# Row maxima of a causal attention: the mask added on VectorE instead of by a matmul

## The chip, the cores and the metric

The kernel runs on one core of a Trainium2 chip. The metric is device time in microseconds (us). The engines are TensorE (PE; its weight loads are listed apart as PEld), VectorE (DVE), ScalarE (ACT), GpSimd (POOL) and SyncE (SP, which issues most DMAs). Each works through its own instructions in order, and semaphores order them between engines. SBUF is the working memory, with 128 partitions; PSUM holds the results of matmuls in 8 banks of 512 fp32 columns.

## What is computed

The reference is a two-layer transformer on x of shape (2, 1024, 256). Each layer is an attention and a mixture of experts, both with a layer norm modulated by a conditioning vector. Layer 0 is a causal softmax attention with 16 heads of 16 channels and rotary embedding, then 8 experts of which each token takes 2. Layer 1 is a causal attention with squared scores and no softmax, then four expert layers of 16 experts, 8 taken. What matters here is the softmax of layer 0:

```python
scores = jnp.einsum('bhqd,bhkd->bhqk', Q, K) / scale
causal = jnp.tril(jnp.ones((S, S), dtype=bool))
scores = jnp.where(causal, scores, jnp.float32(-jnp.inf))
attn = jax.nn.softmax(scores, axis=-1)
out = jnp.einsum('bhqk,bhkd->bhqd', attn, V)
```

## The kernel before

The program is written engine by engine, each engine's instructions in an order set by hand. Work runs over units (layer L, batch b). A unit of attention has a projection over 8 tiles of 128 tokens (`project`) and then `attend`, which runs over the list `STEPS[L]`. The 16 heads form 4 groups (g) of 4 heads (j); two heads share a "pair" of rows in `Q`, and the keys stand in `K[0]` (KA) and `K[1]` (KB).

The softmax subtracts a row's maximum. The scores are made twice. First, with query tile i on the partitions, for the maxima: `max_products` on PE multiplies the query tile with the keys 0 to (i+1)·128, in one chunk of up to 512 columns, or in two (`max_chunks`: widths 128, 256, 384, 512, 384+256, 512+256, 512+384 and 512+512 for i = 0 to 7). Then `maxima` on VectorE reduces each chunk into a column of `MP` (line 1244). The last chunk of a query tile holds the block on the diagonal, where keys after the query have to be left out: PE adds -1e30 there, with a second matmul into the last 128 columns that multiplies `MQB` (the mask, bf16) with the identity `IDB` (line 1654). A group thus has 32 such blocks in 48 chunks, and the kernel 256 in 384 chunks.

The maxima of a group are merged (step "msc"), transposed by PE ("ms"), written to DRAM and read back as rows of `Q`, so that the second product, transposed with keys on the partitions (step "st", line 1730), has the maximum already subtracted. ScalarE takes its exponential (line 969), GpSimd zeroes what lies above the diagonal (line 769), and "pv" multiplies with V (line 1743).

The maxima of group 0 are interleaved with the projection (`early_maxes`), on PSUM banks 1 and 5 in turn. Of those of groups 1 to 3, the first 13 steps (`COVER`), along with the merge of group 0, stand ahead of the first score step and use the six banks 6, 7, 0, 1, 2 and 3 in turn; the rest alternates with score steps, one max step behind each, on banks 6 and 7 alone. A max product waits until VectorE has reduced what its bank held (`max_red`), VectorE waits for the product (`max_mm`). Within a group the query tiles come in the order 1, 5, 0, 4, 3, 7, 2, 6. Layer 1 has no maxima.

Of the kernel before, what the change touches and what calls it, by code (L numbers as in the profile page):

```python
# [5 lines left out]
F32 = mybir.dt.float32  # L6
F32R = mybir.dt.float32r
BF16 = mybir.dt.bfloat16
U32 = mybir.dt.uint32
I32 = mybir.dt.int32  # L10
ALU = mybir.AluOpType
ACT = mybir.ActivationFunctionType
AX_X = mybir.AxisListType.X

P = 128
# [25 lines left out]
BIG = 3.0e38  # L41
# [5 lines left out]
C_THR, C_SLOT, C_SC, C_BE, C_MQ, C_W = 640, 648, 672, 673, 801, 929  # L47
# [16 lines left out]
def adaln_kernel(nc, x, cT0, wmod0, wqkv0, bqkv0, wo0, bo0, wg, w1, w3, w2,  # L64
                 cT1, wmod1, wqkv1, wo1, gamma, beta, gw1, ew1, consts, out):
    ctx = ExitStack()
    with ctx:
# [3 lines left out]
        def tally(name):  # L71
            return Tally(sem(name))

        def sb(name, shape, dt, scope=ctx):
            return scope.enter_context(nc.sbuf_tensor(name, shape, dt))

        PS = ctx.enter_context(nc.psum_tensor("PS", [P, 8, 512], F32))
# [5 lines left out]

        X = sb("X", [P, T, D], F32)
        CST = sb("CST", [P, C_W], F32)
        IDB = sb("IDB", [P, P], BF16)
        MQB = sb("MQB", [P, P], BF16)
        BE = sb("BE", [P, P], F32R)
        CS = sb("CS", [P, 2, KC, B], F32)
        CB = sb("CB", [P, KC, B, P], F32)  # L90
# [5 lines left out]
        ident = CST[:, C_ID:C_ID + P]  # L96
# [3 lines left out]
        Q = sb("Q", [P, HN // 2, S], F32R, sa)  # L100
# [14 lines left out]
        MP = sb("MP", [P, 4, TB, 2], F32, sa)  # L115
# [121 lines left out]
        cvt = sem("cvt")  # L237
# [34 lines left out]
        max_mm = tally("max_mm")  # L272
        max_red = tally("max_red")
# [189 lines left out]
        bank, bank_free, last_reader = {}, {}, {}  # L463
# [10 lines left out]
        for L, b in UNITS:  # L474
# [3 lines left out]
            for s in range(TB + 4):  # L478
                for part in range(2):
                    for st in early_maxes(L, s, part):  # L480
                        for c in range(len(max_chunks(st[2]))):
                            key = (L, b) + st + (c,)
# [5 lines left out]
            for st in STEPS[L]:  # L488
                key = (L, b) + st
# [612 lines left out]
        def _(dve):  # L1102
# [7 lines left out]
            dve.memset(BOZ[:, :].bitcast(F32), 0.0).then_inc(cvt, 1)  # L1110
            dve.memset(MP[:, :, :, :], -BIG).then_inc(cvt, 1)
            dve.wait_ge(loaded, 48)
            dve.tensor_copy(IDB[:, :], ident).then_inc(cvt, 1)
            dve.tensor_copy(MQB[:, :], CST[:, C_MQ:C_MQ + P]).then_inc(cvt, 1)
            dve.tensor_copy(BE[:, :], CST[:, C_BE:C_BE + P]).then_inc(cvt, 1)
            dve.wait_ge(silu_c, 1)

# [120 lines left out]
            def maxima(L, b, st):  # L1238

                _, g, i, j = st  # L1240
                for c, (c0, w) in enumerate(max_chunks(i)):
                    key = (L, b) + st + (c,)
                    max_mm.wait(dve, key)
                    dve.tensor_reduce(MP[:, j, i, c:c + 1], PS[:, bank[key], 0:w], AX_X, ALU.max).then_inc(max_red.sem, 1)  # L1244
                return key

            def project(L, b):
# [91 lines left out]
            for t in range(T):  # L1339
                last = dve.bn_stats(STAT[:, t, :], X[:, t, :])  # L1340
            link(last)
            for t in range(T):
                last = dve.bn_aggr(MV[:, t, :], STAT[:, t, :])
# [29 lines left out]
            for t in range(T):  # L1373
                last = dve.max(T8[:, t, :], LG[:, t, 0:E0])
# [6 lines left out]
            for t in range(T):  # L1381
                dve.match_replace(RP[:, t, :], R2[:, t, :], LG[:, t, :], -BIG)
                last = dve.match_replace(RP1[:, t, :], R1[:, t, :], LG[:, t, :], -BIG)
# [220 lines left out]
        def _(pe):  # L1604
# [37 lines left out]
            def max_products(L, b, st):  # L1642

                _, g, i, j = st
                pair, keys = 2 * g + j // 2, K[j % 2]
                for c, (c0, w) in enumerate(max_chunks(i)):
                    free((L, b) + st + (c,))
                    to = bank[(L, b) + st + (c,)]
                    last = c0 + w == (i + 1) * P
                    ins = pe.matmul(PS[:, to, 0:w], Q[:, pair, i * P:(i + 1) * P], keys[:, pair, c0:c0 + w],  # L1650
                                    start=True, stop=not last, skip_group_check=True)
                    if last:

                        ins = pe.matmul(PS[:, to, w - P:w], IDB[:, :], MQB[:, :], start=False, stop=True,  # L1654
                                        skip_group_check=True)
                    ins.then_inc(max_mm.sem, 1)

            def project(L, b):
                use = ("A", L, b)
# [126 lines left out]
            for s in range(T + 1):  # L1786
                if s < T:
                    normalised_transposes(("F", 0), s, HF[:, s, :])
                if s:
                    t = s - 1  # L1790
                    ht_hi.wait(pe, (("F", 0), t))
                    for k in range(KC):
                        ins = pe.matmul(PS[:, 6, t * E0:(t + 1) * E0], HG[:, t % 2, k, :], WG[:, k, :],
                                        start=k == 0, stop=k == KC - 1)
# [213 lines left out]
```

## Time and profile before

| what | value |
|---|---|
| time, median of 3 runs | 2229.58 us (2228.79 to 2229.98) |
| the profiled execution | 2228.1 us |
| its span, first to last instruction | 2226.7 us |
| mean granted TensorE clock | 0.924 of full speed |
| PE busy | 1880.4 us (84%) |
| PEld busy | 1396.1 us (63%) |
| VectorE busy | 1326.3 us (60%) |
| ScalarE busy | 671.4 us (30%) |
| GpSimd busy | 616.9 us (28%) |

The profile is one execution, taken by the hardware profiler. Attention of layer 0 fills about the first 535 us: batch 0 until about 280, batch 1 after it; then come the experts of layer 0, layer 1's attention, and from about 1440 us its four expert layers. Times of matmuls are modelled and overlap: the next matmul starts long before the one ahead is shown to end. A group of instructions is shown with its count, its busy time and the mean of one; "idle before" is the time its engine stood, with the engine, tile and line that it waited for. A granted clock of 1.00 is 2.4 GHz, 0.50 is 1.2 GHz.

### The profile page before, as it was taken

The page shows a single profiled execution, that of the slowest core. Times are in us where ns is not written, and L with a number is a line of the kernel's source. Part 1 is how long each engine was busy: PE and PEld are TensorE (multiplying, and loading weights), DVE is VectorE, ACT ScalarE, POOL GpSimd, SP SyncE. Part 2 cuts the span into 40 slices and gives each one's busy share as a digit, 9 for nine tenths or more (in the row PEclk, how much of TensorE's full clock was granted, in tenths as well). Part 3 has the DMA queues.
Part 4 walks back from the last instruction along what each step waited for, and adds up shares of the span by engine and source line. Part 5 has one row for each costly group of instructions (what it writes and reads, how often), then busy time and mean ns, then how long its engine had stood idle before and what let it go on. Part 6 is the DMA issues. An engine that isn't in the chain of part 4 may idle for free.

```text
span 2226.7 us, 30621 instructions
## 1 busy us (share of the span) xinstructions
PE 1880.4 (84%) x9990; PEld 1396.1 (63%) x9990; DVE 1326.3 (60%) x3168; ACT 671.4 (30%) x1215; POOL 616.9 (28%) x928
## 2 busy tenths in 40 slices
PE   4799878997169999961788788699999999999998
PEld 3554465445158899951534544478878877887886
DVE  7776267645523333346655645676676666667667
ACT  2445543564222222224654555310010011001000
POOL 5212351224645545025333433311101001010100
PEclk8889997997579999985899989799999999999999
DMA  4000000001233322121000000100000000000001
GB/s 172 1 3 2 2 1 2 3 3 64 97 98 94 115 82 81 32 81 43 1 1 1 1 1 1 53 20 28 19 20 29 19 19 20 29 19 20 29 9 38
DMA packets 49526, 75.19 MB, mean 34 GB/s; under 512 B 5780, under 2 KB 39318, under 8 KB 49400
## 3 DMA queue, kind: packets, MB, share of 16 engines
q1 hardware_dynamic: 42632, 45.88, 6.4%
q0 software_dynamic: 6768, 27.66, 3.9%
q8 instruction: 75, 1.23, 0.2%
q14 instruction: 51, 0.42, 0.1%
HBM read 56.74 MB, written 16.78 MB: 33 GB/s over the span
## 4 chain that ended last, share of the span: by engine, by line
PE 70%; DVE 15%; ACT 6%; issue 4%; POOL 3%; DMA 1%; DVEq 0%; SPq 0%; POOLq 0%; ACTq 0%
PE PS L1613 46%; PE PS L1743 6%; PE PS L1730 6%; PE PS L1650 4%; DVE MP L1244 3%; ACT PR L969 2%; PE PS L1701 2%; POOL slot_in L810 1%; PE PS L1837 1%; DVE AC L1546 1%; ACT KA L941 1%; PE PS L1624 1%; DMA ON<-slot_out,IX 1%; PE PS L1634 1%; PE PS L1654 1%
## 5 line engine op out<-in xcount | busy, mean ns | idle before, releaser
L1546 DVE SCALAR_TENSOR_TENSOR AC<-PS,WP,AC 128x256 f32<-128x256 f32 x896 | 392.7, 479 | 204.4 <-PE PS L1613 199.2
L1613 PE MATMUL PS<-EH,XH 128*128 128x512 f32 x1024 | 410.3, 401 | 0.3
L1613 PE MATMUL PS<-EH,XL 128*128 128x512 f32 x1024 | 404.8, 395 | 0.0
L1613 PE MATMUL PS<-EL,XH 128*128 128x512 f32 x1024 | 404.6, 395 | 0.0
L969 ACT ACTIVATE PR<-PS 128x1024 f32<-128x1024 f32 (+4 forms) x448 | 269.4, 655 | 233.6 <-PE PS L1730 231.5
L769 POOL TENSOR_SCALAR_AFFINE_SELECT PR<-PR 128x128 f32<-128x128 f32 x512 | 147.2, 292 | 393.4 <-ACT PR L969 321.1
L857 POOL TENSOR_TENSOR EL<-ER,EH 128x1024 fp32r<-128x1024 f32 x32 | 77.3, 2416 | 638.6 <-ACT EH L1066 638.6
L1244 DVE TENSOR_REDUCE MP<-PS 128x1 f32<-128x512 f32 (+3 forms) x384 | 198.1, 552 | 75.1 <-PE PS L1654 50.1
L1613 PEld LDWEIGHTS PS<-EH,XH 128*128 128x128 f32 x1024 | 193.3, 189 | 45.2 <-DVE AC L1546 2.1
L1613 PEld LDWEIGHTS PS<-EH,XL 128*128 128x128 f32 x1024 | 193.2, 189 | 45.0
L1613 PEld LDWEIGHTS PS<-EL,XH 128*128 128x128 f32 x1024 | 193.5, 189 | 41.8
L1066 ACT ACTIVATE EH<-ER 128x1024 fp32r<-128x1024 f32 x32 | 34.0, 1061 | 535.1 <-PE PS L1613 535.1
L1613 PE MATMUL PS<-WB,XTH 128*128 x624 | 183.0, 374 | 2.1 <-DVE XTL L1441 1.1
L1743 PE MATMUL PS<-PR,V 128*17 128x512 f32 (+3 forms) x1536 | 148.8, 490 | 1.5 <-POOL PR L769 1.5
L1730 PE MATMUL PS<-Q,KA 128*128 128x512 f32 (+3 forms) x384 | 131.5, 400 | 16.6 <-DVE PR L1302 10.6
L1730 PE MATMUL PS<-Q,KB 128*128 128x512 f32 (+3 forms) x384 | 128.4, 389 | 15.4 <-ACT PR L969 8.1
L1613 PEld LDWEIGHTS PS<-WB,XTH 128*128 128x128 f32 x624 | 113.9, 189 | 17.5 <-issue 2.7
L1730 PEld LDWEIGHTS PS<-Q,KA 128*128 128x128 f32 x384 | 67.2, 195 | 85.7 <-ACT PR L969 46.4
L1613 PE MATMUL PS<-WB,XTL 128*128 x312 | 114.9, 368 | 0.0
L1613 PE MATMUL PS<-WB,HH 128*128 x546 | 104.6, 292 | 6.7 <-issue 5.1
L1450 DVE TENSOR_TENSOR GG<-PS,SI 128x512 f32<-128x512 f32 x78 | 48.7, 625 | 100.9 <-PE PS L1613 100.9
L1701 PE MATMUL PS<-CST,PR 128*128 128x128 f32 x512 | 83.6, 319 | 23.6 <-POOL PR L757 15.0
(281 smaller groups left out, 3028.7 us busy)
## 6 DMA issues: line engine op xcount, KB each, us to landing
ER<-in_ew SPq DMA_DIRECT2D x64, 256.0 KB, 2.8
R<-in_w POOLq DMA_DIRECT2D x14, 896.0 KB, 5.1
RW<-in_w POOLq DMA_DIRECT2D x7, 896.0 KB, 5.7
XT<-slot_in SPq DMA_DIRECT2D x39, 128.0 KB, 2.2
slot_out<-YO SPq DMA_DIRECT2D x39, 128.0 KB, 1.7
slot_in<-OT SPq DMA_DIRECT2D x19, 256.0 KB, 7.3
X<-in_x SPq DMA_DIRECT2D x1, 2048.0 KB, 11.5
out_x<-OUT_T SPq DMA_DIRECT2D x16, 128.0 KB, 1.7
```

Of the source, the lines that this page charges most:

```text
L769: pool.affine_select(out=diag, in_=diag, compare_op=ALU.is_ge, fill=0.0, base=0, pattern=[[1, P]], channel_multiplier=-1).then_inc(p_mask. ...
L857: pool.tensor_tensor(EL[:, par, :, :, :], ER[:, par, :, :, :], EH[:, par, :, :, :].bitcast(F32), ALU.subtract).then_inc(er_lo, 1)
L969: act.activation(PR[:, k % 2, j, k * P:S], src, ACT.Exp if L == 0 else ACT.Square, scale=1.0 if L else 0.25).then_inc(p_act.sem, 1)
L1066: act.activation(EH[:, par, :, :, :], ER[:, par, :, :, :], ACT.Copy).then_inc(er_hi, 1)
L1244: dve.tensor_reduce(MP[:, j, i, c:c + 1], PS[:, bank[key], 0:w], AX_X, ALU.max).then_inc(max_red.sem, 1)
L1450: dve.tensor_tensor(GG[:, c0:c0 + w], PS[:, 2 * h + 1, 0:w], SI[:, c0:c0 + w], ALU.mult).then_inc(up_gate, 1)
L1546: dve.scalar_tensor_tensor(out=acc, in0=PS[:, 2 + t % 4, e * D:(e + 1) * D], scalar=weights[:, t, e:e + 1], in1=acc, op0=ALU.mult, op1=ALU ...
L1613: ins = pe.matmul(out_, a, w, start=first and n == 0, stop=last and n == len(pairs) - 1, skip_group_check=True)
L1650: ins = pe.matmul(PS[:, to, 0:w], Q[:, pair, i * P:(i + 1) * P], keys[:, pair, c0:c0 + w], start=True, stop=not last, skip_group_check=True)
L1701: ins = pe.transpose(PS[:, 6 + h, a * P:(a + 1) * P], src[t % 2][:, 2 * pair:2 * pair + 2, :].rearrange("p h c -> p (h c)"), ident)
L1730: ins = pe.matmul(PS[:, to, lo - 512 * c:512], keys[:, pair, k * P:(k + 1) * P], Q[:, pair, lo:hi], start=True, stop=True)
L1743: ins = pe.matmul(PS[32 * j:32 * j + HD + 1, 4 + c, lo - 512 * c:512], V[:, k, 4 * g + j, :], PR[:, k % 2, j, lo:hi], start=k == 0, stop=k ...
```

## The change

The mask leaves PE. `IDB` and `MQB` are dropped, and a table `CAUSAL` of 512 columns takes their place: zeros, and in the last 128 columns the mask in fp32. For a chunk with a diagonal block VectorE runs one operation, `tensor_tensor_reduce`, which adds the last w columns of `CAUSAL` to the w columns of scores in PSUM, writes the sum back to PSUM in place, and puts the maximum of the sums into `MP`. A chunk without a diagonal block keeps the plain reduction.

```diff
-        IDB = sb("IDB", [P, P], BF16)
-        MQB = sb("MQB", [P, P], BF16)
+        CAUSAL = sb("CAUSAL", [P, 512], F32)
...
-            dve.tensor_copy(IDB[:, :], ident).then_inc(cvt, 1)
-            dve.tensor_copy(MQB[:, :], CST[:, C_MQ:C_MQ + P]).then_inc(cvt, 1)
+            dve.memset(CAUSAL[:, 0:512 - P], 0.0).then_inc(cvt, 1)
+            dve.tensor_copy(CAUSAL[:, 512 - P:512], CST[:, C_MQ:C_MQ + P]).then_inc(cvt, 1)
...
-                    dve.tensor_reduce(MP[:, j, i, c:c + 1], PS[:, bank[key], 0:w], AX_X, ALU.max).then_inc(max_red.sem, 1)
+                    if c0 + w < (i + 1) * P:
+                        dve.tensor_reduce(MP[:, j, i, c:c + 1], PS[:, bank[key], 0:w], AX_X, ALU.max).then_inc(max_red.sem, 1)
+                        continue
+                    dve.tensor_tensor_reduce(PS[:, bank[key], 0:w], PS[:, bank[key], 0:w],
+                                             CAUSAL[:, 512 - w:512], 1.0, -BIG, ALU.add, ALU.max,
+                                             MP[:, j, i, c:c + 1]).then_inc(max_red.sem, 1)
...
-                    last = c0 + w == (i + 1) * P
-                    ins = pe.matmul(PS[:, to, 0:w], Q[:, pair, i * P:(i + 1) * P], keys[:, pair, c0:c0 + w],
-                                    start=True, stop=not last, skip_group_check=True)
-                    if last:
-
-                        ins = pe.matmul(PS[:, to, w - P:w], IDB[:, :], MQB[:, :], start=False, stop=True,
-                                        skip_group_check=True)
-                    ins.then_inc(max_mm.sem, 1)
+                    pe.matmul(PS[:, to, 0:w], Q[:, pair, i * P:(i + 1) * P], keys[:, pair, c0:c0 + w],
+                              start=True, stop=True).then_inc(max_mm.sem, 1)
```

On PE, where the last max steps of the cover end and the first score steps begin (a product PS<-KB,Q or PS<-KA,Q is for the maxima, PS<-MQB,IDB is the mask, PS<-Q,KA and PS<-Q,KB are scores), before:

```order
L1654 MATMUL PS<-MQB,IDB 128x128
L1730 MATMUL PS<-Q,KA 128x512 x2
L1650 MATMUL PS<-KB,Q 128x512 x2
L1654 MATMUL PS<-MQB,IDB 128x128
L1730 MATMUL PS<-Q,KB 128x512 x2
L1650 MATMUL PS<-KB,Q 128x384
L1654 MATMUL PS<-MQB,IDB 128x128
L1730 MATMUL PS<-Q,KA 128x512 x2
```

and after:

```order
L1728 MATMUL PS<-Q,KA 128x512 x2
L1653 MATMUL PS<-KB,Q 128x512 x2
L1728 MATMUL PS<-Q,KB 128x512 x2
L1653 MATMUL PS<-KB,Q 128x384
L1728 MATMUL PS<-Q,KA 128x512 x2
```

The mask products are gone and the rest keeps its order; a score product now follows the max product itself. On VectorE, at the merge of group 0 and the max steps around it, before:

```order
L1244 TENSOR_REDUCE MP<-PS 128x1 x8
L1277 TENSOR_REDUCE MX<-MP 128x32
L1278 TENSOR_SCALAR MX<-MX 128x32
L1279 CAST MS<-MX 128x4x8
L1280 TENSOR_TENSOR MS<-MX,MS 128x4x8
L1244 TENSOR_REDUCE MP<-PS 128x1 x3
```

and after (ISA with CAUSAL is the new operation):

```order
L1244 TENSOR_REDUCE MP<-PS 128x1
L1246 ISA PS,MP<-PS,CAUSAL 128x512
L1246 ISA MP 128x1
L1281 TENSOR_REDUCE MX<-MP 128x32
L1282 TENSOR_SCALAR MX<-MX 128x32
L1283 CAST MS<-MX 128x4x8
L1284 TENSOR_TENSOR MS<-MX,MS 128x4x8
L1246 ISA PS,MP<-PS,CAUSAL 128x256
L1246 ISA MP 128x1
L1244 TENSOR_REDUCE MP<-PS 128x1
L1246 ISA PS,MP<-PS,CAUSAL 128x256
L1246 ISA MP 128x1
```

Each diagonal block is now two instructions on VectorE, the operation and one that writes a single column of `MP`; chunks without a diagonal block are as before.

## Rows read from the trace of the kernel before

**Rows 1.** The page, the chain that ended last: by engine, then by line.

```profile
PE 70%; DVE 15%; ACT 6%; issue 4%; POOL 3%; DMA 1%; DVEq 0%; SPq 0%; POOLq 0%; ACTq 0%
PE PS L1613 46%; PE PS L1743 6%; PE PS L1730 6%; PE PS L1650 4%; DVE MP L1244 3%; ACT PR L969 2%; PE PS L1701 2%; POOL slot_in L810 1%; PE PS L1837 1%; DVE AC L1546 1%; ACT KA L941 1%; PE PS L1624 1%; DMA ON<-slot_out,IX 1%; PE PS L1634 1%; PE PS L1654 1%
```

**Rows 2.** Busy time by stretch; columns: stretch, its length, engines, PE clock, DMA, GB/s.

```profile
52.00:93.00 41.00, 32.94 (x209) 26.00 (x209) 31.51 (x65) 19.90 (x41) 15.28 (x21) 1.00 0.00 1
...
113.00:129.00 16.00, 15.00 (x53) 8.75 (x52) 14.90 (x34) 2.07 (x3) 0.29 (x1) 0.66 0.02 4
132.00:230.00 98.00, 93.19 (x576) 47.85 (x578) 65.33 (x133) 52.15 (x80) 22.88 (x79) 1.00 0.01 2
```

**Rows 3.** Waits in 52 to 113 us: who for whom, us in total, times, longest.

```profile
PE PS L1650 <- DVE MP L1244: 5.2, 8, 2.1
```

**Rows 4.** Waits in 132 to 230 us.

```profile
DVE MP L1244 <- PE PS L1654: 24.4, 26, 2.1
PEld PS L1650 <- DVE MP L1244: 23.0, 59, 0.8
...
DVE MP L1244 <- PE PS L1650: 4.6, 15, 0.8
...
PE PS L1650 <- DVE MP L1244: 1.5, 5, 0.4
```

**Rows 5.** Lines 1654 and 1244 in 132 to 230 us: count, ns min/median/max, forms.

```profile
L1654 PE MATMUL PS<-MQB,IDB x78: 228/230/234, 131.8 to 227.7; 128*128 128x128 bf16 x78
...
L1244 DVE TENSOR_REDUCE MP<-PS x117: 290/557/693, 132.1 to 228.1; 128x1 f32<-128x512 f32 x49, 128x1 f32<-128x384 f32 x30, 128x1 f32<-128x256 f32 x28, 128x1 f32<-128x128 f32 x10
```

**Rows 6.** Groups by shape: count, busy us, mean ns, idle before and releasers.

```profile
L1244 DVE TENSOR_REDUCE MP<-PS 128x1 f32<-128x512 f32 x160 | 107.6, 688 | 47.1 <-PE PS L1654 31.9 <-PE PS L1650 11.8
...
L1654 PE MATMUL PS<-MQB,IDB 128*128 128x128 bf16 x256 | 61.9, 243 | 0.0
...
L1450 DVE TENSOR_TENSOR GG<-PS,SI 128x512 f32<-128x512 f32 x39 | 27.0, 692 | 45.3 <-PE PS L1613 45.3
...
L1244 DVE TENSOR_REDUCE MP<-PS 128x1 f32<-128x128 f32 x32 | 8.8, 285 | 2.9 <-PE PS L1654 2.6
```

**Rows 7.** Timeline of PE: start us, duration us, instruction, [idle before].

```profile
53.12 0.39 PE L1613 MATMUL PS<-WL,HTH 128*128 128x512 f32 x1
53.35 0.39 PE L1613 MATMUL PS<-WH,HTL 128*128 128x512 f32 x1
...
145.66 0.51 PE L1650 MATMUL PS<-KB,Q 128*128 128x512 f32 x1
...
146.00 0.23 PE L1654 MATMUL PS<-MQB,IDB 128*128 128x128 bf16 x1
...
146.04 0.48 PE L1730 MATMUL PS<-Q,KA 128*128 128x512 f32 x1
```

**Rows 8.** Timeline of VectorE, operations of several kinds.

```profile
20.85 1.17 DVE L1343 BATCH_NORM_AGGREGATE MV<-STAT 128x2 f32<-128x6 f32 x16
...
35.80 0.42 DVE L1144 SCALAR_TENSOR_TENSOR MOD<-GT 128x256 f32<-128x256 f32 x1
...
75.34 0.68 DVE L1215 TENSOR_TENSOR PR<-PS,CST 128x512 f32<-128x512 f32 x1
75.94 0.75 DVE L1219 TENSOR_TENSOR PR<-PS,CST 128x256 f32<-128x256 f32 x2
...
117.54 0.18 DVE L1278 TENSOR_SCALAR MX<-MX 128x32 f32<-128x32 f32 x1
```

**Rows 9.** Timeline of VectorE in the projection of batch 0.

```profile
73.80 0.42 DVE L1203 TENSOR_TENSOR HTL<-PS,HTH 128x256 fp32r<-128x256 f32 x1 [0.94 <-ACT HTH L907]
...
110.83 1.29 DVE L1244 TENSOR_REDUCE MP<-PS 128x1 f32<-128x512 f32 x2 [0.90 <-PE PS L1650]
```

**Rows 10.** Timeline of VectorE at the start.

```profile
4.85 3.47 DVE L1113 CAST IDB<-CST 128x128 bf16<-128x128 f32 x1 [0.84 <-DMA CS<-in_cT]
...
8.44 7.16 DVE L1120 COPY CB<-CS 128x512 f32<-128x512 f32 x1
```

## The prediction

> **What bounds the kernel now.** Start with the chain that ended last: TensorE (PE) carries 70% of it, VectorE 15%, and the maxima of layer 0 alone (MP, L1244) 3% against 4% for their products (L1650) [rows 1]. So the change trades work between the two engines that end things last, and shares of busy time over the span would not tell who gains. That has to be read stage by stage. Each of the two batches passes through three stretches that hold maxima; the rows are of batch 0, and batch 1 repeats the pattern.
>
> - **A, 52 to 113 us:** projection, with the 32 blocks of group 0 put in early. Neither PE nor VectorE is full (33 and 32 of 41 us in its first part) [rows 2]. PE itself stands 5.2 us for maxima [rows 3].
> - **B, 113 to 129 us:** the 13 steps of cover before the first scores. VectorE is busy 14.9 of 16 us; the PE clock is granted at 0.66, partly at its lower level of 1.2 GHz [rows 2]. VectorE sets the pace.
> - **C, 132 to 230 us:** a max step between two score steps. PE is busy 93.2 of 98 us, VectorE 65.3 [rows 2]. PE looks like the bound, but its weight loads for the maxima's products wait for a bank that VectorE has to free 59 times (23.0 us), although the matmuls themselves stand for it only 5 times (1.5 us); VectorE waits for a product 41 times (24.4 + 4.6 us) [rows 4]. The two engines pass two banks (6 and 7) back and forth, and either can be late.
>
> There are 256 mask products [rows 6], 128 a batch. They fall 32, 18 and 78 into A, B and C: 78 is counted [rows 5], 32 is the 8 x 4 blocks of group 0, and 18 is what remains.
>
> **What is removed.** The mask product takes little time itself, and delays what follows. Matmuls of 512 columns with their weights loaded ahead step every 0.23 us and show 0.39 each. A max product begins at 145.66 and shows 0.51, so its columns flow from 0.12 later, 145.78, to 146.01, and there (146.00) the mask product starts. The score product behind starts at 146.04 and shows 0.48, so it flows from 0.09 later, 146.13 [rows 7]. So one mask product costs PE 0.12 us where nothing else is waited for: 128 x 0.12 = 15.4 us a batch as the most that PE could give back. VectorE also gets its block earlier, since the mask product ended at 146.23 and the plain product at 146.17: by 0.06 us.
>
> **What is added.** VectorE's plain maximum takes 688 ns for 512 columns and 285 for 128; a two-input operation from PSUM and SBUF takes 692 at 512 [rows 6]. So the operation itself should cost about 5 ns more. No row shows one that writes its result back to PSUM, and none shows the second instruction that the new operation needs, which puts the running maximum into MP. That one is bounded by small operations. Back to back, 16 of them take 1.17 us in all, a step of 0.07. One that waits for its predecessor takes 0.18 (117.54), and the large operation ahead would also lose the 0.08 by which the next one overlaps it now (75.34 + 0.68 against 75.94) [rows 8]. That gives 0.07 to 0.27 us a block (less than 0.07 is excluded: it is an instruction more, on an operation that is not shorter). I take 0.08, the low end plus the 5 ns and a little, because a read of one column behind 128 to 512 columns goes through the same engine in order, as the 16 small operations did.
>
> The Trainium skill speaks against this: VectorE: DVE Perf Modes, The DRAIN you can't avoid, says that after every operation the next does not start until the pipeline is empty. By that rule the step would be 0.69 and not 0.60 for two 512-column operations, and the read would cost as in the first rival below. The trace's start at 75.94 disagrees with it for operations without an accumulator; for the read no row decides.
>
> **The sum for one batch.**
> - A: with 1 to 4 blocks of 128 to 512 columns in one chunk (16 blocks), PE goes from one product to the next and VectorE still has 0.94 us spare in the step at 73 us [rows 9], which hides 4 x 0.08. Gain 16 x 0.12 = 1.9 us. In the later 16 blocks VectorE frees a bank, waits for the next product (0.90 us at 110.83) and goes on [rows 9]; the longer block falls into that wait and PE's gain into PE's own wait for banks. Zero. If that cover is gone, 16 x 0.08 = 1.3 us.
> - B: VectorE has no idle time to hide in, and PE's gain ends in its wait for banks: 18 x 0.08 = +1.4 us.
> - C: there are 117 maxima, so as many products [rows 5], and 59 of these found their bank late [rows 4]: PE's gain lands for the other half, 78 x 0.5 x 0.12 = -4.7 us. The other 39 blocks pay VectorE's 0.08, less 0.06 in the 35% (41 of 117) where VectorE stood waiting: 39 x (0.08 - 0.02) = +2.3 us. Half of that is taken, since the late weight load lies under the matmul ahead in most: +1.2. Together -3.5 us.
>
> That is -1.9 + 1.4 - 3.5 = -4.0 us a batch, -8.0 us for both. Nothing else moves: the scores, ScalarE's exponentials and the rows of maxima sent through DRAM keep their order, and layer 1 has no maxima. At the start two casts on VectorE become a memset and a copy. The first cast is shown until 8.3 us (4.85 + 3.47) and the copy of CB behind it until 15.6 (8.44 + 7.16), both many times what a full 128x512 operation takes [rows 6, 10]: something else holds them, not their own size. I take zero; if nothing held them, the new memset would cost at most one such operation, under 0.7 us once.
>
> The profiled execution took 2228.1 us (span 2226.7); with -8.0 it would take 2220.1. The median of the runs is 2229.58, so I forecast **2221.6 us** there.
>
> **Rivals.**
> 1. *The read stands behind the whole operation (slower).* At 0.22 us a block, near the middle of the upper part: A, where the spare 0.94 us of the first 16 blocks just covers 4 x 0.22, keeps -1.9 and loses about 0.3 in the later ones; B costs 18 x 0.22 = +4.0; in C the cover of the loads is used up and the 39 blocks pay in full, 39 x (0.22 - 0.02) - 4.7 = +3.1. That is +5.5 a batch, +11: 2241 us. At 0.27 it is B +4.9, A about 0, C 39 x 0.25 - 4.7 = +5.0, or more where further products are then held: at least +20 for both, 2250. It decides from the price where the terms cancel: -1.9 - 4.7 + 18 p + 39 (p - 0.02) is zero at p = 0.13 us a block with the 39 paying in full, and with half of them at 0.18. For it: no row prices the read. Against it: every pair of operations without a wait overlaps in these rows.
> 2. *The operation runs at half rate (slower).* A column costs (688 - 285) / 384 = 1.05 ns, a diagonal block has 336 columns on average over its eight widths, so half rate adds 0.35, 0.43 with the read. B: +7.7; A: 32 x 0.43 = 13.8, less some 5 of waits; C: 65.3 + 78 x 0.43 = 98.8 us of VectorE work in a stretch of 98, so VectorE becomes its bound, and with half of its 29 us of waits left the stretch grows by about 15. With A's 9 that is +32 a batch: about 2294 us. An operation with three operands on two fp32 tiles of SBUF takes 0.42 for 256 columns, the full rate [rows 8], which speaks against it. The Trainium skill, Vector Engine (DVE) Microarchitecture Reference, Points that are easy to get wrong, states that such operations with two non-bf16 SBUF sources halve their throughput for want of a port for the accumulator; here one source is in PSUM, and the 0.42 disagrees for one without an accumulator.
> 3. *It gives back what it takes (no change).* At 0.12 to 0.18 a block the terms cancel within some 4 us: 2226 to 2233. This needs only a read that half overlaps.
> 4. *The PE clock.* Less for PE to do could leave it longer at 1.2 GHz, as in B (granted 0.66) [rows 2]. Ten microseconds more of that in C, where PE works 95% of the time, cost 5 us a batch: +10 - 8, about 2232. Against it, C runs at 1.00 throughout with PE busy 9.5 tenths.
>
> **How the numbers follow.** The forecast case (0.07 to 0.11 a block) has 0.56; its own range is 2214 to 2226, the low end with PE's gain landing for three quarters of C's blocks and VectorE's price there hidden (78 x 0.75 x 0.12 = 7.0; -1.9 + 1.4 - 7.0 = -7.5 a batch). Rival 3 has 0.15, rival 1 0.17, rival 2 0.06, rival 4 0.06. A measurement of this kernel can tell about 0.2% (4.5 us) from no change: faster means below 2225.1, slower above 2234. Of the forecast case 0.48 is faster and 0.08 the same, of rival 3 0.02 and 0.13; of rival 4 0.04 is the same and 0.02 slower; the rest is slower. That makes 0.50, 0.25 and 0.25. The range from 2214 to 2243 leaves out half rate, the dear end of rival 1 and a little below: under 0.2.
>
> **What would show it.** The new operation's row at 512 columns near 0.69 and the step from it to the next block near 0.68: forecast right; a step of 0.8 or more: rival 1; a row above 1.1: rival 2. B longer by 1 to 2 us, not 4. In C the load of a score product close behind its max product, PE's 59 waits for banks about as many but not longer, and the whole stretch 3 to 4 us shorter. In A steps shorter by 0.4 us while blocks have one chunk. The clock of C still 1.00. The forecast is wrong if the read costs over 0.13, or if VectorE's time in C, now 65.3, grows by much more than 78 x 0.08 = 6 us.

## The result, and the profile after

The changed kernel took 2224.76 us (median of 20 runs), the kernel before 2228.83 beside it: a ratio of 0.9982, interval 0.9976 to 0.9988, or 4.1 us less where 8.0 were forecast. In a second set of runs it was 0.9994 (0.9985 to 1.0003): the changed kernel's median was nearly the same there (2224.18), that of the kernel before was not (2224.93). So the change gains between nothing and 5 us; it sits at the edge of what the prediction called no change. The profiled execution took 2221.3 us (span 2219.8, mean clock 0.924 as before).

The chain that ended last, of the changed kernel, beside [rows 1]:

```profile
PE 69%; DVE 16%; ACT 6%; issue 4%; POOL 3%; DMA 2%; DVEq 0%; SPq 0%; POOLq 0%; ACTq 0%
PE PS L1617 47%; PE PS L1741 6%; PE PS L1728 5%; PE PS L1653 4%; ACT PR L968 2%; PE PS L1699 2%; DVE PS L1246 2%; DVE MP L1244 1%; POOL slot_in L809 1%; PE PS L1835 1%; DVE AC L1550 1%; PE PS L1628 1%; ACT KA L940 1%; DMA ON<-slot_out,IX 1%; PE PS L1638 1%
```

The mask's own line is gone from it. Scores fell from 6% to 5%, and the maxima (L1244 and L1246) stayed at 3% together: a small shift from PE to VectorE, nothing more.

Busy time in the three stretches, beside [rows 2], with the same columns:

```profile
52.00:93.00 41.00, 33.09 (x184) 26.54 (x183) 30.77 (x82) 19.52 (x40) 15.08 (x21) 0.91 0.00 1
113.00:129.00 16.00, 13.83 (x30) 7.64 (x31) 15.02 (x49) 0.84 (x1) 0.00 (x0) 0.61 0.02 5
132.00:230.00 98.00, 89.94 (x515) 44.91 (x518) 71.18 (x219) 54.42 (x84) 23.68 (x81) 1.00 0.01 2
```

In C, PE is busy 3 us less in the same 98 us and VectorE 6 us more. The first line holds a thing that was not foreseen there: in A the PE clock was granted at 0.91, where it had been 1.00. The third line hides another: it starts at 132 us, after the beginning of C. Busy time just ahead of it, before and after:

```profile
129.00:132.00 3.00, 3.00 (x16) 1.93 (x17) 2.56 (x5) 3.00 (x4) 1.09 (x4) 1.00 0.00 0
```

```profile
129.00:132.00 3.00, 2.97 (x11) 1.92 (x10) 2.61 (x7) 1.95 (x3) 0.58 (x2) 0.80 0.00 0
```

The changed kernel begins C at 126.93, and TensorE works at the lower level, 1.2 GHz, for the first 3.3 us of it; the kernel before was back at 1.00 when its C began. The other profiles say the same: 3.3 to 5.5 us in each batch of the changed kernel, none before.

Waits in 132 to 230 us (us in total, times, longest), beside [rows 4]:

```profile
PEld PS L1653 <- DVE MP L1246: 24.8, 55, 0.9
DVE PS L1246 <- PE PS L1653: 19.4, 17, 2.0
...
PEld PS L1653 <- DVE MP L1244: 5.3, 16, 0.5
PE PS L1653 <- DVE MP L1246: 4.4, 15, 0.5
DVE MP L1244 <- PE PS L1653: 3.5, 9, 0.9
```

Late banks have become more: 71 weight loads (55 + 16) wait 30.1 us, where 59 waited 23.0, and 15 matmuls stand 4.4 us where 5 stood 1.5. VectorE waits for products less, 22.9 us instead of 29.0. PE's gain partly turned into waiting for VectorE.

The price of the new operation, by shape (count, busy us, mean ns of one, idle before), beside [rows 6]:

```profile
L1244 DVE TENSOR_REDUCE MP<-PS 128x1 f32<-128x512 f32 x96 | 66.1, 689 | 11.7 <-PE PS L1653 8.7
L1246 DVE CUSTOM_DVE_ANT_0 PS<-PS,CAUSAL 128x512 f32<-128x512 f32 x64 | 44.6, 702 | 28.6 <-PE PS L1653 27.5
...
L1246 DVE DVE_READ_ACCUMULATOR2_ANT MP<- 128x1 f32 x256 | 35.9, 140 | 0.0
```

The operation shows 702 ns, 13 more than the plain maximum, and the read of the accumulator, which writes the maximum into MP, 140. What these cost is not their sum. VectorE's timeline in C:

```profile
148.00 0.70 DVE L1246 CUSTOM_DVE_ANT_0 PS<-PS,CAUSAL 128x512 f32<-128x512 f32 x1 [1.50 <-PE PS L1653]
148.62 0.14 DVE L1246 DVE_READ_ACCUMULATOR2_ANT MP<- 128x1 f32 x1
148.62 0.69 DVE L1244 TENSOR_REDUCE MP<-PS 128x1 f32<-128x512 f32 x1
149.35 0.70 DVE L1246 CUSTOM_DVE_ANT_0 PS<-PS,CAUSAL 128x512 f32<-128x512 f32 x1
```

The next maximum begins at 148.62, the moment the read does. Over all blocks of 512 columns the closest two starts are 0.606 us apart, after a plain maximum 0.601 (0.597 in the kernel before): VectorE's step is dearer by 0.005 to 0.009 us. But the bank is given back by the read, and the read ends at 148.62 + 0.14 = 148.76, that is 0.06 after the operation (148.70). PE's weight loads in the same place:

```profile
148.81 0.19 PEld L1653 LDWEIGHTS PS<-KB,Q 128*128 128x128 f32 x1 [0.82 <-DVE MP L1246]
```

It had stood 0.82 us for that bank, and starts 0.05 after the read's end. Counted from the operation's start, the bank comes back after 0.758 us (median of the 64 blocks of 512), after 0.691 with the plain maximum: 0.067 later. The read costs VectorE next to nothing and the bank 0.07 us. That is the late release, the second of the three theories that the next runs test.

### The profile page after: what moved, and what is told of

It reads as the page before. It is cut to its first block, busy times and chain, and to the rows that moved or that the text cites. A ratio compares the mean times of both kernels' runs of the same rounds, so it can differ in the third digit from the quotient of the medians.

```text
span 2219.8 us, 30365 instructions
## 1 busy us (share of the span) xinstructions
PE 1863.7 (84%) x9734; PEld 1380.5 (62%) x9734; DVE 1337.4 (60%) x3424; ACT 670.9 (30%) x1215; POOL 617.1 (28%) x928
## 4 chain that ended last, share of the span: by engine, by line
PE 69%; DVE 16%; ACT 6%; issue 4%; POOL 3%; DMA 2%; DVEq 0%; SPq 0%; POOLq 0%; ACTq 0%
PE PS L1617 47%; PE PS L1741 6%; PE PS L1728 5%; PE PS L1653 4%; ACT PR L968 2%; PE PS L1699 2%; DVE PS L1246 2%; DVE MP L1244 1%; POOL slot_in L809 1%; PE PS L1835 1%; DVE AC L1550 1%; PE PS L1628 1%; ACT KA L940 1%; DMA ON<-slot_out,IX 1%; PE PS L1638 1%
## 5 line engine op out<-in xcount | busy, mean ns | idle before, releaser
L1246 DVE CUSTOM_DVE_ANT_0 PS<-PS,CAUSAL 128x256 f32<-128x256 f32 (+3 forms) x256 | 128.5, 516 | 42.7 <-PE PS L1653 40.8
L1728 PE MATMUL PS<-Q,KA 128*128 128x512 f32 (+3 forms) x384 | 125.9, 385 | 17.6 <-DVE PR L1306 9.9
L1728 PE MATMUL PS<-Q,KB 128*128 128x512 f32 (+3 forms) x384 | 122.7, 374 | 15.9 <-ACT PR L968 8.6
L1454 DVE TENSOR_TENSOR GG<-PS,SI 128x512 f32<-128x512 f32 x78 | 48.7, 624 | 101.3 <-PE PS L1617 101.3
```

What stands on the lines that cost most here:

```text
L1246: dve.tensor_tensor_reduce(PS[:, bank[key], 0:w], PS[:, bank[key], 0:w], CAUSAL[:, 512 - w:512], 1.0, -BIG, ALU.add, ALU.max, MP[:, j, i, ...
L1454: dve.tensor_tensor(GG[:, c0:c0 + w], PS[:, 2 * h + 1, 0:w], SI[:, c0:c0 + w], ALU.mult).then_inc(up_gate, 1)
L1728: ins = pe.matmul(PS[:, to, lo - 512 * c:512], keys[:, pair, k * P:(k + 1) * P], Q[:, pair, lo:hi], start=True, stop=True)
```

## The experiments

**How the stretches are measured.** In every trace: A from the start of the first max product of a batch to that of the 49th (the first of group 1), B from there to the first score product, C from there to the end of the last maximum. The marks come from the timelines, for example, in the changed kernel's batch 0, 51.83, 117.54 and 126.93 on PE and 228.17 (228.03 + 0.14) on VectorE:

```profile
51.83 0.30 PE L1653 MATMUL PS<-KA,Q 128*128 128x128 f32 x1 [0.38 <-DVE KB L1269]
...
117.54 0.84 PE L1653 MATMUL PS<-KA,Q 128*128 128x256 f32 x2
...
126.93 0.76 PE L1728 MATMUL PS<-Q,KA 128*128 128x512 f32 x1 [0.54 <-DVE MP L1246]
```

```profile
228.03 0.14 DVE L1246 DVE_READ_ACCUMULATOR2_ANT MP<- 128x1 f32 x1
```

Stretches in us (two batches), and times of the runs. A dash stands where a kernel ran once:

| kernel | A | B | C | median us | ratio to before (interval) |
|---|---|---|---|---|---|
| before | 64.1, 64.1 | 9.06, 9.05 | 103.3, 103.3 | 2228.83 | 1 |
| before again (e10) | 62.4, 63.1 | 9.06, 9.06 | 103.3, 103.4 | 2228.38 | - |
| changed | 65.7, 61.5 | 9.38, 9.38 | 101.3, 101.6 | 2224.76 | 0.9982 (0.9976 to 0.9988) |
| changed again (e6) | 65.1, 61.7 | 9.38, 9.38 | 102.0, 101.5 | 2224.18 | 0.9994 (0.9985 to 1.0003) |
| changed, third (e12) | 64.6, 61.5 | 9.38, 9.38 | 101.6, 101.6 | 2221.56 | - |
| plain maximum, no mask (e1) | 61.0, 61.2 | 9.02, 9.02 | 99.4, 99.5 | 2217.61 | 0.9957 (0.9943 to 0.9971) |
| both masks (e2) | 65.4, 64.6 | 9.42, 9.42 | 105.7, 105.7 | 2237.65 | 1.0044 (1.0031 to 1.0057) |
| sums of banks 6, 7 to SBUF (e3) | 62.6, 62.6 | 9.30, 9.31 | 99.3, 99.2 | 2219.33 | 0.9965 (0.9954 to 0.9977) |
| step dearer (e4) | 65.7, 64.3 | 9.94, 9.94 | 104.4, 103.8 | 2233.88 | 1.0035 (1.0022 to 1.0049) |
| all sums to SBUF (e5) | 64.3, 61.1 | 9.15, 9.15 | 99.8, 99.8 | 2217.02 | 0.9965 (0.9951 to 0.9978) |
| half maxima, mask (e7) | 58.6, 57.8 | 6.77, 6.79 | 94.3, 94.3 | 2194.36 | - |
| half maxima, no mask (e8) | 56.1, 57.0 | 6.76, 6.71 | 89.2, 89.3 | 2178.70 | - |
| sums beside the scores (e9) | 65.1, 61.6 | 9.38, 9.39 | 101.9, 101.5 | 2221.87 | - |
| mask on PE in A (e11) | 64.5, 64.5 | 9.28, 9.28 | 99.6, 99.6 | 2218.03 | 0.9960 (0.9946 to 0.9974) |

B and C repeat within 0.1 to 0.7 us between batches and executions, and A moves by 4: read B and C to a few tenths, A only over several.

**Plain maximum, no mask (e1): what PE gives back when VectorE pays nothing.**

```diff
-                    if c0 + w < (i + 1) * P:
+                    if True:
                         dve.tensor_reduce(MP[:, j, i, c:c + 1], PS[:, bank[key], 0:w], AX_X, ALU.max).then_inc(max_red.sem, 1)
```

> The changed kernel with a plain maximum for every chunk, so the mask is in neither place (it is left out, and the rows' maxima run over later keys too). It shows what PE gives back when VectorE pays nothing. First theory, the sum of the forecast with its price set to zero: A -1.9, B 0, C -4.7 us a batch, so 13 us less than the kernel before (ratio 0.994) and 9 less than the changed kernel. Second theory, late release: in the trace of the changed kernel the next operation starts as soon as without the read (0.616 us after a 512-column one, 0.605 before), but the read that frees the bank ends 0.06 us after the operation, which is itself 0.014 longer, so banks come back 0.075 later; without that, C should be 2 to 4 us a batch shorter than in the changed kernel, and the total 4 to 8 us under it (ratio to before 0.994 to 0.9965). Third theory, something else holds C (scores, exponentials): no difference from the changed kernel, ratio 0.998, and C as long as there (111 us from the 49th product to the last maximum of batch 0).

It took 0.9957, or 9.6 us less than before: in C 3.8 us a batch less than before and 2.1 less than the changed kernel. That is the late release's 2 to 4, and against the third theory: VectorE's new operation costs C 2.1 us a batch. The forecast's 4.7 for PE's gain in C was 3.8.

**Both masks (e2): what VectorE's operation costs when PE gains nothing.**

```diff
+        IDB = sb("IDB", [P, P], BF16)
+        MQB = sb("MQB", [P, P], BF16)
...
+                    last = c0 + w == (i + 1) * P
-                    pe.matmul(PS[:, to, 0:w], Q[:, pair, i * P:(i + 1) * P], keys[:, pair, c0:c0 + w],
-                              start=True, stop=True).then_inc(max_mm.sem, 1)
+                    ins = pe.matmul(PS[:, to, 0:w], Q[:, pair, i * P:(i + 1) * P], keys[:, pair, c0:c0 + w],
+                                    start=True, stop=not last, skip_group_check=True)
+                    if last:
+                        ins = pe.matmul(PS[:, to, w - P:w], IDB[:, :], MQB[:, :], start=False, stop=True,
+                                        skip_group_check=True)
+                    ins.then_inc(max_mm.sem, 1)
```

> The changed kernel with the mask products kept on PE as well (the mask is added twice, which changes no maximum that matters). It shows what VectorE's new operation costs when PE gains nothing. First theory, 0.08 us of VectorE a block as in the forecast: B +1.4, C +1.2 to +2.3, A 0 a batch, so +5 to +7 us (ratio 1.002 to 1.003), half of it in B. Second theory, late release by 0.075 us and 0.014 us of VectorE's own time: B within 0.4, C up to 59 late banks x 0.075 = +4.4, half of that likely, so +4 to +8 us, nearly all of it in C. Third theory: within 2 us of before.

It took 1.0044, 9.8 us more, beyond what either theory gave it (5 to 7 and 4 to 8). B grew by 0.37 and C by 2.4 us a batch: of the two the place is C, as the late release has it, and not B. A was longer too (65.4 and 64.6), which no theory had; that adds some 3 us. The two parts do not add up: -9.6 alone and +9.8 alone make +0.2, and the change made -4.1.

**Sums of banks 6 and 7 to SBUF (e3).** HTH and HTL, the projection's tiles, are idle during `attend` and hold 512 fp32 columns each:

```diff
+            SUMS = {6 + n: t[:, :, :, :].rearrange("p a k c -> p (a k c)") for n, t in enumerate((HTH, HTL))}
...
-                    dve.tensor_tensor_reduce(PS[:, bank[key], 0:w], PS[:, bank[key], 0:w],
+                    sums = SUMS[bank[key]][:, 0:w] if g and bank[key] >= 6 else PS[:, bank[key], 0:w]
+                    dve.tensor_tensor_reduce(sums, PS[:, bank[key], 0:w],
```

> The changed kernel, but where the block stands in bank 6 or 7 (all of C and a third of B) the sums are written to a tile of SBUF that is idle there instead of back into the bank. If the write into PSUM is what makes the operation longer than a plain maximum (702 against 688 ns at 512 columns), its row falls to about 690 and the release comes 0.012 earlier: under 1 us in all. If writing into a bank that PE fills next costs more than the rows show, C becomes shorter by more than 1 us a batch. By the second theory (late release by the read) neither: within 2 us of the changed kernel.

The second theory's "neither" fell: C went down by 2.3 us a batch, to 99.3 us (99.5 with a plain maximum), and the whole to 0.9965. VectorE's timeline tells why:

```profile
153.91 0.69 DVE L1249 CUSTOM_DVE_ANT_0 HTH<-PS,CAUSAL 128x512 fp32r<-128x512 f32 x1 [0.95 <-PE PS L1656]
154.53 0.08 DVE L1249 DVE_READ_ACCUMULATOR2_ANT MP<- 128x1 f32 x1
154.53 0.69 DVE L1246 TENSOR_REDUCE MP<-PS 128x1 f32<-128x512 f32 x1
```

The read now takes 0.08, where it took 0.14. So the late release is real, and it is not the read's own: the read ends late because its operation wrote to PSUM. With the sums in SBUF the bank comes back 0.699 us after the operation's start (median), 0.008 after the plain maximum's 0.691, and with it all that the new operation cost C is gone. The clock of C does not differ here: it begins with 3.3 us at the lower level, as in the changed kernel.

**Step dearer (e4): 0.06 us more of VectorE a block.**

```diff
+        SPARE = sb("SPARE", [P, 8], F32)
...
+                    dve.tensor_copy(SPARE[:, bank[key]:bank[key] + 1], CST[:, 0:1])
                     dve.tensor_tensor_reduce(PS[:, bank[key], 0:w], PS[:, bank[key], 0:w],
```

> The changed kernel with a copy of a single column ahead of each of the 256 new operations: VectorE pays about 0.07 us more a block, and the bank is released that much later. By the sum of the forecast: A 0, B 18 x 0.07 = +1.3, C between 39 x 0.07 / 2 = +1.4 and 39 x 0.07 = +2.7 a batch, so +5 to +8 us on the changed kernel, that is between +1 and +4 on the kernel before. By the second theory each late bank of C pays (59 x 0.07 = 4.1 a batch): +7 to +11 us on the changed kernel, most of it in C. By the third: only B's 1.3 a batch, under +3.

It took 1.0035: 7.8 us more than before, so 9 to 12 more than the changed kernel (by its two ratios), past the sum of the forecast (5 to 8) and in the upper part of the second theory (7 to 11) or just beyond. C grew by some 2.5 us a batch over the changed kernel (TensorE was at the lower level for 6.3 and 4.8 us of it, so a few tenths may be the clock's), B by 0.56. What VectorE's timeline shows of the copy is small:

```profile
113.59 0.14 DVE L1247 COPY SPARE<-CST 128x1 f32<-128x1 f32 x1
113.65 0.69 DVE L1248 CUSTOM_DVE_ANT_0 PS<-PS,CAUSAL 128x512 f32<-128x512 f32 x1
```

0.06 us a block turned a gain into a loss: the point where the change stops paying lies well under the 0.13 us that the prediction named.

**All sums to SBUF (e5).** Banks 0 to 3 of B and 1 and 5 of A write to quarters of ON, which is idle then:

```diff
+            def sums_at(g, n):
+                if n >= 6:
+                    return (HTH, HTL)[n - 6][:, :, :, :].rearrange("p a k c -> p (a k c)")
+                flat_on = ON[:, :, :].rearrange("p t d -> p (t d)")
+                return flat_on[:, 512 * (n % 4):512 * (n % 4) + 512] if n < 5 else flat_on[:, 0:512]
...
-                    dve.tensor_tensor_reduce(PS[:, bank[key], 0:w], PS[:, bank[key], 0:w],
+                    dve.tensor_tensor_reduce(sums_at(g, bank[key])[:, 0:w], PS[:, bank[key], 0:w],
```

> The sums of all 256 new operations go to idle tiles of SBUF, none into PSUM (before: only those from banks 6 and 7). Late release: A and B now too get their banks 0.07 us earlier than in the changed kernel; C stays at the 99.3 us that it took with the sums of banks 6 and 7 in SBUF (first score product to last maximum; changed kernel 101.2 and 101.6). Total like the kernel with the plain maximum and no mask, ratio to before 0.9945 to 0.9965, and no worse than the run with C alone in SBUF (0.9965). If the SBUF write helped there by chance of the clock, it falls back to the changed kernel's 0.998.

0.9965 again, in a set of its own: the gain was no chance of one execution. B fell from 9.38 to 9.15, near the 9.05 of before. By shape, the reads of this kernel and one of its operations:

```profile
L1253 DVE DVE_READ_ACCUMULATOR2_ANT MP<- 128x1 f32 x256 | 21.0, 82 | 0.0
...
L1253 DVE CUSTOM_DVE_ANT_0 ON<-PS,CAUSAL 128x512 f32<-128x512 f32 x18 | 12.0, 685 | 1.0 <-PE PS L1660 1.0
```

All 256 reads take 82 ns instead of 140, whether the sums go to HTH and HTL, or to ON, which holds plain fp32; 512 columns take 685 into ON instead of 702. In this set the median was 2217.02, that of the changed kernel 2224.18.

**Sums beside the scores (e9)** tells PSUM from writing over the source:

```diff
-                    dve.tensor_tensor_reduce(PS[:, bank[key], 0:w], PS[:, bank[key], 0:w],
+                    o = 256 if w <= 256 else 0
+                    dve.tensor_tensor_reduce(PS[:, bank[key], o:o + w], PS[:, bank[key], 0:w],
```

> The changed kernel, but blocks of 128 and 256 columns write their sums into the upper half of the same bank instead of over the scores; 384 and 512 stay in place. In the changed kernel the read after the operation ends 0.059 us after it with sums in PSUM (read 0.141 long) and 0.007 after it with sums in SBUF (0.083). If writing to PSUM is what makes the read late, the read behind the narrow blocks stays at 0.141; if writing over its own source is, it falls to 0.083 behind them and stays at 0.141 behind the wide ones.

```profile
L1247 DVE CUSTOM_DVE_ANT_0 PS<-PS,CAUSAL 128x256 f32<-128x256 f32 x96 | 40.7, 428 | 12.7 <-PE PS L1654 12.5
L1247 DVE DVE_READ_ACCUMULATOR2_ANT MP<- 128x1 f32 x256 | 36.1, 141 | 0.0
```

The read stays at 141 ns behind narrow and wide blocks alike. PSUM as the target is what makes it late, not writing over its own source.

**Changed again (e6), before again (e10) and changed a third time (e12): the clock in A.**

> The changed kernel once more, on the chip of this set. Ratio 0.998; C again 101.2 to 101.6 us in both batches. Open is A: in the first profile it took 65.7 us in batch 0 (before 64.1) and 61.5 in batch 1 (before 64.1), with the PE clock granted at 0.83 and 0.89 around 72 to 93 and 322 to 343 us. If the longer A of batch 0 comes with the change, it is there again; if it is the clock of one execution, A moves by 1 to 3 us with the clock granted.

> The kernel before, once more, for the PE clock of stretch A (first max product to the 49th). Its first profile had the clock at 1.00 from 52 to 92 us and A 64.07 and 64.11 us in the two batches; in the changed kernel, twice, a stretch of 4 us between 72 and 88 was granted 0.57, and A took 65.7 and 65.1 in batch 0, 61.5 and 61.7 in batch 1. If the dip comes with the change, it is absent here and A is 64.1 again in both; if it is an execution's own, it can be here as well and A differs by 1 to 3 us from 64.1.

> The changed kernel a third time, for A beside the kernel before in the same set: A 65 to 66 us in batch 0 and 61.5 in batch 1 with the dip between 72 and 88 us if it comes with the change; 61 to 62 in both if not. B 9.38, C 101.3 to 102.

Batch 0's A was 65.7, 65.1 and 64.6 in the changed kernel and 64.1 and 62.4 before; batch 1's was 61.5 to 61.7 against 64.1 and 63.1. Over all executions that is 63.4 on both sides (mean of 6 and of 4): A gained nothing on the whole, because batch 0 gives back what batch 1 gains. The mean clock granted over A goes with it: before 0.85 and 0.85, then 0.91 and 0.88; in the changed kernel 0.78, 0.77 and 0.82 in batch 0, and 0.86 in batch 1 each time. Part of the later half of A is at 1.2 GHz in both kernels (before, from 93 us on); what is new is a first fall at 72 or 80 us. The kernel before takes 64.1 us at 0.85 and 63.1 at 0.88, so at 0.86 it would take about 63.6 (an estimate), and the changed kernel takes 61.5 to 61.7: at the same clock A does gain some 2 us.

Busy time in slices of 4 us, of the changed kernel (first profile), its third and the kernel before (second profile):

```profile
68.00:72.00 4.00, 2.23 (x19) 1.71 (x17) 3.83 (x8) 3.34 (x8) 0.88 (x2) 1.00 0.01 2
72.00:76.00 4.00, 4.00 (x12) 3.21 (x13) 3.65 (x9) 0.19 (x1) 1.44 (x2) 0.57 0.01 4
```

```profile
68.00:72.00 4.00, 2.58 (x20) 1.99 (x19) 3.93 (x10) 3.31 (x7) 1.23 (x2) 1.00 0.01 2
72.00:76.00 4.00, 3.66 (x9) 2.90 (x10) 3.56 (x10) 0.54 (x2) 1.43 (x2) 0.58 0.02 4
```

```profile
68.00:72.00 4.00, 3.75 (x30) 3.17 (x29) 3.94 (x8) 1.84 (x4) 2.21 (x4) 1.00 0.00 0
72.00:76.00 4.00, 3.01 (x17) 2.22 (x16) 3.06 (x6) 2.02 (x5) 1.44 (x2) 1.00 0.01 2
```

In the changed kernel PE was busy 2.2 to 2.6 of the 4 us ahead of the fall, and then worked at a clock of 0.57, mostly the lower level of 1.2 GHz; before it was busy 3.75 there and kept 1.00. That a less busy PE brings the fall is not settled by it. The changed kernel's second profile was as little busy (2.24) and fell at 80 us, not at 72, and the plain-maximum kernel was as little busy and kept its clock in these slices:

```profile
68.00:72.00 4.00, 2.31 (x20) 1.80 (x18) 3.79 (x7) 3.35 (x8) 0.96 (x2) 1.00 0.01 2
72.00:76.00 4.00, 4.00 (x24) 3.49 (x25) 3.63 (x8) 0.62 (x2) 1.43 (x2) 1.00 0.01 4
```

**Mask on PE in A (e11): one part undone**, on top of e3:

```diff
-                    if c0 + w < (i + 1) * P:
+                    if g == 0 or c0 + w < (i + 1) * P:
                         dve.tensor_reduce(MP[:, j, i, c:c + 1], PS[:, bank[key], 0:w], AX_X, ALU.max).then_inc(max_red.sem, 1)
...
+                    last = g == 0 and c0 + w == (i + 1) * P
```

> One part undone: the 64 blocks of group 0 (A of both batches) keep their mask products and the plain maximum; groups 1 to 3 use the new operation, with sums in SBUF where banks 6 and 7 hold the block. A should be as before (64.1) if its clock stays up, or 1 to 3 us longer where it dips; B about 9.3, C 99.3 as with the sums in SBUF. If the longer A of batch 0 came with the missing mask products, this keeps 4 us a batch of C and loses nothing in A: ratio 0.996. If leaving them out of A gains in spite of the clock, as the plain maximum without a mask says (61.0 and 61.2), it is 2 to 4 us slower than that with sums in SBUF everywhere (0.9965): 0.9975 to 0.9985.

0.9960, no different from 0.9965 with sums in SBUF. That is the time of the first branch; the second's 0.9975 to 0.9985 lies just outside the interval. But the traces do not bear out its reason: A took 64.5 in both batches at a mean clock of 0.84, where the kernel of e3, without mask products in A, took 62.6 at 0.83; and the clock fell in its batch 0 too, although its A runs the same products as before:

```profile
76.00:80.00 4.00, 2.79 (x22) 2.04 (x20) 3.23 (x6) 3.02 (x7) 0.00 (x0) 1.00 0.02 4
80.00:84.00 4.00, 3.54 (x15) 2.68 (x14) 3.71 (x8) 0.32 (x1) 1.43 (x2) 0.75 0.00 0
```

The kernel with both masks, which keeps every mask product, falls at 81 us as well. So the missing mask products are not what the fall needs. What brings it stays open.

**Half maxima with and without the mask (e7, e8): does VectorE hold C?** Both take each maximum over the first half of a chunk's columns:

```diff
-                        dve.tensor_reduce(MP[:, j, i, c:c + 1], PS[:, bank[key], 0:w], AX_X, ALU.max).then_inc(max_red.sem, 1)
+                        dve.tensor_reduce(MP[:, j, i, c:c + 1], PS[:, bank[key], 0:w // 2], AX_X, ALU.max).then_inc(max_red.sem, 1)
```

> The kernel before, with every maximum taken over the first half of a chunk's columns only (the other half is left out), so VectorE frees each bank 0.14 to 0.27 us earlier, and the mask product stays. Only its C is of interest, beside that of the next kernel. C falls from 103.3 us to some 98 to 101 if banks from VectorE held PE there; it stays at 103 if they did not.

> As the kernel before it in this set, half maxima, but without the mask products (mask left out). With the banks no longer late, all 78 mask products of C should come off its time: 78 x 0.12 = 9.4 us less than with them, where only 3.9 came off at the full maxima (103.3 to 99.4). If C falls by about 4 again, the banks were not what kept the other half, and scores and exponentials are.

With the same work on PE, half of VectorE's took 9.0 us out of C (103.3 to 94.3), more than expected. So VectorE, busy two thirds of C, does hold it through the two banks, though not alone: without the mask products 5.1 more came off (to 89.3), not 9.4 and not 4. Late banks were not gone, as the waits of the second show (132 to 220 us):

```profile
DVE MP L1244 <- PE PS L1653: 32.5, 49, 2.4
...
PEld PS L1653 <- DVE MP L1244: 16.0, 47, 0.9
```

47 weight loads still find their bank late, so this pair cannot tell whether the other 4 us are held by the banks or by scores and exponentials. It was not followed further.

## Why the prediction was right and where it was wrong

**Sign and range held; the size was half.** Forecast -8.0 us, measured -4.1 in one set of runs and -1.3 in the other, where the interval reaches no change; 2224.76 lies in 2214 to 2243. That it does is in part luck: the range holds no change as well, and errors of both signs in the three terms offset each other. The sum by its own terms, in us a batch (measured: means of three executions of the changed kernel against two of before):

| term | forecast | measured |
|---|---|---|
| A | -1.9 | 0.0 (+1.9 in batch 0, -2.0 in batch 1) |
| B | +1.4 | +0.32 |
| C | -3.5 | -1.8 |
| sum | -4.0 | -1.5 |

That is -3.0 us for both batches in these traces. The spans differ by more, 6.5 us (2226.7 and 2226.9 before; 2219.8, 2220.9 and 2220.1): some 2.3 lie behind the attention, where the prediction said that nothing else moves (last section).

**The step that failed is the price of the read and its place.** The prediction put 0.08 us on VectorE's step. Measured are 0.005 to 0.009 on the step and 0.067 on the release of the bank. The rows of before could not show that the two part: a plain maximum ends, frees its bank and lets the next begin in one instruction. The size was about right and its place wrong, and the place decides:

- B, where VectorE sets the pace, pays 0.32 / 18 = 0.018 us a block, not 0.08. With all sums in SBUF 0.10 of the 0.32 us is left, so most of it is the late release too. The term was four times too dear.
- C, where two banks go back and forth, pays by the release: 2.1 us a batch (99.5 with the plain maximum, 101.6 with the change) where +1.2 was put. "PE's 59 waits for banks about as many but not longer" was the mark that would show it, and it came out against the forecast: 71 waits and 30.1 us, from 59 and 23.0.
- The prediction let PE's gain in C land for half of the blocks, 4.7 us. The plain maximum shows 3.8: the right size, a little high. Part of what is missing is the clock at the start of C: executions of one kernel with some 2 us more of C at the lower level took 0.1 to 0.5 us longer there, which for the first 3.4 us makes 0.1 to 0.8 (an estimate).

**Rival 1 was half right.** The read does stand behind its operation, but only the bank waits for it, not VectorE's next operation: the step is 0.61, not 0.8. The break-even was put too high. The change pays with the release 0.067 later (-4.1 us), and it loses 7.8 us with 0.06 more on both step and release: by a straight line between these two the gain is gone at some 0.02 beyond what was measured, 0.09 in all and not 0.13 to 0.18 (at 0.01 beyond, if the second set's -1.3 is taken). That line is an estimate.

**Rival 2 fell.** 512 columns take 702 ns, not above 1.1 us. The Trainium skill's rule on halved throughput (Vector Engine (DVE) Microarchitecture Reference, Points that are easy to get wrong) speaks of two sources in SBUF; with one source in PSUM, the 702 shows no such loss.

**The rule on the pipeline drain does not show here.** Where the prediction weighed it, the next operation follows at 0.606 us and not at 0.70. The Trainium skill, VectorE: DVE Perf Modes, Two Vector instructions with no wait between them, names an operation with an accumulator output as two instructions and lets one start before the earlier ones have finished unless its operands hold it; the trace agrees, with the maximum behind starting at 148.62 beside the read, before the operation's end at 148.70.

**Rival 3 came close to the outcome, for another reason.** Gain and cost nearly cancel (2224.76, its times were 2226 to 2233), by two banks that come back late and by A, not by a read that half overlaps.

**Rival 4 happened in small, and mostly in another place.** In C the clock was at 1.00 only behind the first 3.3 to 5.5 us, not throughout as in the kernel before. The larger part was in A of batch 0, where the first fall came some 20 to 30 us after its start instead of 41; going by the granted clock, that took the term of A away. In batch 1, without that early fall, A gained 2.0, as much as was forecast (1.9). What brings the fall stays open.

**The start cost nothing**, as put: the first max product began at 51.83 us, before at 52.21.

**A version that beats both.** With the sums in SBUF the change is worth 0.9965 (two versions, two sets of runs) in place of 0.9982 or 0.9994 (2217.02 beside 2224.18 in one set); nothing is computed otherwise. That is about the 0.9957 of a kernel that leaves the mask out.

## What to carry to other kernels

When an operation gets a second instruction, ask three things apart: when the engine can start its next one, when the result is there, and when the buffer comes free. Where two engines pass two banks back and forth, the last of the three is what the loop pays: here the bank came back 0.07 us later a block, and 78 blocks cost C 2.1 us. Busy time does not tell it from a dearer step: VectorE's in C rose by 5.9 us, 0.075 a block, as a step of 0.08 would have made it, and the step had hardly changed. Send a result that nobody reads (here the masked sums) to idle SBUF and not back into the PSUM bank that the next product waits for.

## What the runs showed of the hardware

- A read of VectorE's accumulator can start together with the instruction behind it: 0.606 us from operation to next operation at 512 columns, 0.601 without a read in the same trace and 0.597 in the kernel before.
- It ends 0.058 us after its operation if that wrote to PSUM (141 ns long), and 0.008 after it if it wrote to SBUF (82), at each of the four widths: the bank came free 358, 481, 615 and 758 ns after the start with PSUM as the target, 299, 423, 556 and 699 with SBUF (medians; 128 to 512 columns).
- The operation itself shows 11 to 17 ns more into PSUM at 512 columns (702 ns on average, against 691 into HTH, 689 into HTL and 685 into ON). But it shows 689 into PSUM too with the copy in front of it (e4), so this part is not settled.
- Not explained: the work after layer 0's attention (from the last product with V to the end of the span), which the change doesn't touch, took 1713.1 and 1712.4 us in the profiles of before and 1713.2 to 1713.5 in the three others without the new operation, but 1709.2 to 1710.9 in all nine with it. Some 2 us of what profiled spans differ by are of this kind; no run here takes it apart.
